# Moving the high terms of gelu(h) times ln_w from VectorE to ScalarE in the seven-product blocks

**Profiler page.** How to read it: one execution, slowest core, us unless ns; L and a number is a source line. 1 busy time by engine, 2 the same in 40 slices (tenths; PEclk the granted TensorE clock), 3 DMA queues, 4 the chain that set the end, 5 groups by cost and what they waited for, 6 DMA issues and landing times.

```text
span 1869.1 us, 27343 instructions; the slowest of 8 cores (1859.5 to 1869.1 us)
## 1 busy us (share of the span) xinstructions
PE 1798.9 (96%) x10138; PEld 994.6 (53%) x10138; DVE 1263.4 (68%) x1925; ACT 565.7 (30%) x738; POOL 34.4 (2%) x67
## 2 busy tenths in 40 slices
PE   7289999999999999999999899999999999999999
PEld 3144444444444444444445677567764777567764
DVE  6888846677678675478773777657774777655653
ACT  0379752133033321022230233313331233313320
POOL 0000000000000000000000000000000000000000
PEclk9589999999999999999999999999999999999999
DMA  9955595300543007400202001220112001110002
GB/s 302 337 173 179 182 281 169 114 1 1 147 158 102 1 1 230 153 12 23 68 12 102 23 23 55 75 75 1 46 46 104 33 23 57 36 68 1 1 1 79
DMA packets 54867, 163.35 MB, mean 87 GB/s; under 512 B 6224, under 2 KB 20688, under 8 KB 52816
## 3 DMA queue, kind: packets, MB, share of 16 engines
q1 hardware_dynamic: 45664, 128.57, 21.4%
q0 software_dynamic: 9072, 33.03, 5.0%
HBM read 130.12 MB, written 31.46 MB: 86 GB/s over the span
## 4 chain that ended last, share of the span: by engine, by line
PE 85%; DVE 5%; DMA 4%; DVEq 2%; issue 2%; ACT 1%; SPq 1%; ACTq 0%; POOLq 0%
PE FB L721 21%; PE FB L870 10%; PE PB L870 9%; PE PB L672 9%; PE PB L827 8%; PE FB L687 6%; PE FB L672 6%; PE PB L687 6%; PE PB L743 3%; PE FB L616 2%; DMA WF<-wf 2%; PE PB L783 1%; PE FB L743 1%; DMA XE<-x 1%; DMA out<-XE 1%
## 5 line engine op out<-in xcount | busy, mean ns | idle before, releaser
L721 PE MATMUL FB<-LT,QF 128*128 128x512 f16 x2048 | 447.4, 379 | 0.3 <-DVE XE L1058 0.2
L721 PEld LDWEIGHTS FB<-LT,QF 128*128 128x128 fp8e4 x2048 | 200.2, 98 | 242.1 <-issue 1.2
L827 PE MATMUL PB<-QP,G 128*128 128x512 fp8e4 x1024 | 222.0, 379 | 0.0
L482 ACT ACTIVATE GTQ<-FB 128x512 f32<-128x512 f32 x128 | 76.0, 594 | 350.8 <-PE FB L721 236.1
L672 PE MATMUL PB<-QP,GG 128*128 128x512 fp8e4 x768 | 177.8, 379 | 0.9 <-DVE GG L1304 0.9
L687 PE MATMUL FB<-QP,GG 128*128 128x512 fp8e4 x768 | 167.4, 379 | 0.0
L827 PEld LDWEIGHTS PB<-QP,G 128*128 128x128 f16 x1024 | 100.1, 98 | 120.5 <-issue 0.6
L870 PE MATMUL PB<-LTW,QF 128*128 128x256 f16 x1024 | 120.4, 276 | 4.9 <-DVE C L1506 4.9
L687 PEld LDWEIGHTS FB<-QP,GG 128*128 128x128 f16 x768 | 74.8, 98 | 88.8
L1079 DVE SCALAR_TENSOR_TENSOR XE<-U,small,XE 128x1024 f32<-128x1024 f32 x29 | 37.2, 1283 | 123.8 <-DMA XE<-x 122.4
L672 PEld LDWEIGHTS PB<-QP,GG 128*128 128x128 f16 x768 | 75.0, 98 | 83.0 <-issue 1.4
(11 more groups left out here) (228 smaller groups left out, 2135.2 us busy)
## 6 DMA issues: line engine op xcount, KB each, us to landing
XR<-wp SPq DMA_DIRECT2D x64, 512.0 KB, 5.2
XR<-x SPq DMA_DIRECT2D x48, 512.0 KB, 5.4
XE<-x POOLq DMA_DIRECT2D x32, 512.0 KB, 3.8
out<-XE POOLq DMA_DIRECT2D x31, 512.0 KB, 2.9
WF<-wf SPq DMA_DIRECT2D x15, 1024.0 KB, 31.0
blocks<-TR SPq DMA_DIRECT2D x28, 512.0 KB, 2.7
XR<-blocks SPq DMA_DIRECT2D x112, 128.0 KB, 3.0
XS<-x SPq DMA_DIRECT2D x12, 512.0 KB, 12.7
```

The lines of the kernel that those rows point to most:

```text
L482: scalar.activation(out=GT(c), in_=F[j % 4], func=AF.Gelu, scale=1.0 / LS(b)).then_inc(a_gelu, 1)
L721: last = tensor.matmul(out=F[j % 4], lhsT=QF[:, j, 128 * d:128 * d + 128], rhs=LT[:, s, d, :], start=(d == 0 and s == 0), stop=(d == 7 and ...
L827: last = tensor.matmul(out=P[tg % 2][:, 512 * hh:512 * hh + 512], lhsT=G[:, j, s, 128 * tg:128 * tg + 128], rhs=QP[:, j, 512 * hh:512 * hh ...
```

**Starting point.**

| what | us |
|---|---|
| timed runs | 1868.56, 2082.68, 2152.18 |
| profiled execution, its own time | 1870.69 |
| span of its slowest core | 1869.1 |
| spans of the eight cores | 1859.5 to 1869.1 |
| busy: TensorE matmul, VectorE, ScalarE | 1798.9 (96%), 1263.4 (68%), 565.7 (30%) |

**Task.**

```python
def absmean(W):                    # weights become -1, 0 or 1
    gamma = mean(abs(W)) + 1e-6
    return sign(W / gamma) * minimum(round(abs(W / gamma)), 1.0)

x = x + attention(layernorm(x), w_qkv, w_o)          # 16 x 2048 x 1024
n = layernorm(x)
h = gelu(einsum('btd,hd->bth', n, absmean(W_fc)))    # h: 4096 wide
h = layernorm(h) * ln_w + ln_b
out = x + einsum('bth,dh->btd', h, absmean(W_proj))
```

**Change tried.** In blocks 4 to 7 the high term of each tile, gelu(h) times ln_w rounded to fp16, is formed by ScalarE as a Copy with a scale, directly behind the gelu of that half. ScalarE waits for its own gelu first, and for TensorE's release of the buffer, as VectorE did. Two new semaphores, `a_h1` and `a_h2`, tell VectorE of the high terms; it goes straight to the low terms. The order of everything else is kept. Block 3, which also calls `hi_of` of VectorE, is not changed.

```diff
--- before.py
+++ after.py
@@ -234,7 +234,7 @@
         p_p1 = sem("p_p1"); p_p2 = sem("p_p2"); p_p3 = sem("p_p3"); p_p4 = sem("p_p4")
         p_p5 = sem("p_p5"); p_p6 = sem("p_p6"); p_p7 = sem("p_p7")
         a_c1 = sem("a_c1"); a_c5 = sem("a_c5"); a_c6 = sem("a_c6")
-        a_g1 = sem("a_g1"); a_g21 = sem("a_g21"); a_g22 = sem("a_g22"); a_q1 = sem("a_q1"); a_q2 = sem("a_q2")
+        a_g1 = sem("a_g1"); a_h1 = sem("a_h1"); a_h2 = sem("a_h2"); a_g21 = sem("a_g21"); a_g22 = sem("a_g22"); a_q1 = sem("a_q1"); a_q2 = sem("a_q2")
         v_c11 = sem("v_c11"); v_c12 = sem("v_c12"); v_c22 = sem("v_c22")
         v_g1 = sem("v_g1"); v_g2 = sem("v_g2"); v_x1 = sem("v_x1"); v_x2 = sem("v_x2"); v_w1 = sem("v_w1"); v_w2 = sem("v_w2")
 
@@ -528,6 +528,17 @@
                                               scale=r1[:, g:g + 1], bias=nb1[:, g:g + 1]).then_inc(a_l4, 1)
                 scalar.preload_act_table(AF.Gelu)
 
+            def hi_of(b, o, j, src):
+
+                at_all = 32 * (b - NF) + o
+                if (at_all - 4) % 32 == 31:
+                    scalar.wait_ge(p_proj, 4 * (NF + (at_all - 4) // 32) + 2)
+                else:
+                    scalar.wait_ge(p_qa, at_all - 3 - (at_all - 4) // 32)
+                return scalar.activation(out=GG[:, o % 4:5 + j:4 + j - o % 4, 0, :],
+                                         in_=src.rearrange("p (h t) -> p h t", h=2), func=AF.Copy,
+                                         scale=lnw[:, j:j + 1])
+
             halves = lambda bank: bank.rearrange("p (i t) -> p i t", i=2)
             for b in range(NF + 1, NB):
                 for s in range(8):
@@ -565,10 +576,17 @@
                     scalar.wait_ge(v_c11, n + 1)
                     scalar.wait_ge(v_c12, n + 1)
                     scalar.activation(out=C1, in_=C1, func=AF.Gelu, scale=1.0 / LS(b)).then_inc(a_g1, 1)
+                    scalar.wait_ge(a_g1, n + 1)
+                    hi_of(b, 4 * s, tile_of(4 * s), C1[:, 0, :])
+                    hi_of(b, 4 * s + 1, tile_of(4 * s + 1), C1[:, 1, :]).then_inc(a_h1, 1)
 
                     scalar.wait_ge(p_p4, n + 1)
                     scalar.activation(out=C2[:, :, 0:256], in_=a_bank, func=AF.Gelu,
                                       scale=1.0 / LS(b)).then_inc(a_g21, 1)
+                    scalar.wait_ge(a_g21, n + 1)
+                    scalar.wait_ge(a_g22, n + 1)
+                    hi_of(b, 4 * s + 2, tile_of(4 * s + 2), C2[:, 0, :])
+                    hi_of(b, 4 * s + 3, tile_of(4 * s + 3), C2[:, 1, :]).then_inc(a_h2, 1)
                 scalar.wait_ge(v_x1, n + 1)
                 scalar.activation(out=C1, in_=C1, func=AF.Square).then_inc(a_q1, 1)
                 scalar.wait_ge(v_x2, n + 1)
@@ -1455,9 +1473,7 @@
                 def terms(s, half, C):
 
                     o = 4 * s + 2 * half
-                    hi_of(b, o, tile_of(o), C[:, 0, :])
-                    hi_of(b, o + 1, tile_of(o + 1), C[:, 1, :])
-                    vector.drain()
+                    vector.wait_ge(a_h2 if half else a_h1, 8 * (b - NF - 1) + s + 1)
                     lo_of(o, tile_of(o), C[:, 0, :])
                     return lo_of(o + 1, tile_of(o + 1), C[:, 1, :])
 
```

**Effect.** The edit hardly moved the run time (+0.22%).

| | before | after |
|---|---|---|
| median of the timed runs, us | 1869.24 | 1873.32 |
| ratio after to before, 95% interval | | 1.0022 (1.0012 to 1.0031) |
| span of the profiled execution, slowest core, us | 1869.1 | 1871.8 |
| spans of the eight cores, mean, us | 1864.8 | 1868.7 |
| busy VectorE, ScalarE, us | 1263.4, 565.7 | 1209.0, 650.0 |

The median of before is now that of 14 runs. Some runs of either kernel had one die at a lower granted clock (2082.68 and 2152.18 us among the three times shown earlier); the ratio leaves them out.

The account below looks back on a forecast made before the run. TensorE was taken to bound the changed blocks. Seven steps without slack at 0.4 us gave 2.8 us, ordinary steps 0 to 0.1 us each, in sum about +3 us on the kernel before: 1873 us, range 1866 to 1884.

Parts of the forecast that it names:

- The sign and the mechanism: Blocks 4 to 7: slower by about 3 us, because the first half's chain from gelu of C1 to the projection's matmuls lengthens.
- the term for the ordinary steps: Ordinary steps: chain has about 0.5 us to spare, less some 0.15 us for the signal; each loses 0 to 0.1 us.
- The term for the seven steps: First step of four blocks and middle step of three, slack already gone: 0.4 us each, 7 x 0.4 = 2.8 us.
- TensorE bounds these blocks, so VectorE's relief buys nothing.: Changed blocks: TensorE waited for VectorE's low terms only 2.4 us in all; VectorE losing 1.76 us per step gains nothing.
- ScalarE cannot start sooner than VectorE did, since it waits for its own gelu.: High terms of C1 on ScalarE: the pair cannot begin before about 1307.6; VectorE's began at 1307.59.
- Two Copies take 1.1 to 1.2 us, and the low terms come 0.4 us late.: First half's chain: two Copies take 1.1 to 1.2 us instead of 0.88; low terms start near 1308.95, 0.4 us later.
- The second half's terms cost nothing.: Terms of C2: a product and two projections come before them, so they cost nothing; gelu of C2 1.2 us later is harmless.
- the base taken: Whole kernel before: profile's span 1869.1 us, 1870.7 us for that execution, 1868.6 us for the best timed one.
- The strongest way to a slower end: Copies do not overlap, over 0.7 us each; low terms 0.8 us later, all 32 steps wait 0.4 us or more: +13 us, 1883 us.

**Why the prediction was right in kind and short in size.**

The prediction was 1873 us, about +3 us: TensorE's wait for the first half's terms grows in seven steps, and the others lose almost nothing. The sign and the mechanism held. The step that failed is the term for the ordinary steps, put at 0 to 0.1 us each and at next to nothing in the sum: 21 of them lost 2.4 us together, the largest part of the loss. The term for the seven steps, 2.8 us, was too large: 2.2 us on the core looked at, 1.9 us in the mean of eight.

The main cause of the outcome, 1873.32 us against 1869.24, ratio 1.0022 (1.0012 to 1.0031): ScalarE forms the two high terms of `C1`, the first pair of tiles of a step, in 1.33 us where VectorE took 0.88, and since VectorE waits for both, its low terms start 2.64 us behind the start of the gelu instead of 2.19. That chain ends at the projection matmuls of TensorE, which is the limit, and it had 0.37 us to spare in ordinary steps and nothing in some others. With the change undone for `C1` only, the ratio to the kernel before was 0.9996 (0.9986 to 1.0006); with it undone for `C2` only, 1.0033 (1.0020 to 1.0045), its extra over the whole change being 2.0 us at the starts of blocks, where TensorE waits for one of VectorE's sums; with the whole change but VectorE told after the first of the two Copies, 0.9995 (0.9986 to 1.0005).

- *TensorE bounds these blocks, so VectorE's relief buys nothing.* Right. VectorE lost 54 us of work and no time came back. With only the high terms of `C2` moved, which takes half of that work away and leaves the chain alone, the kernel took 0.9996 of the time before.
- *ScalarE cannot start sooner than VectorE did, since it waits for its own gelu.* Right: it started 1.21 us behind the start of the gelu, VectorE had started 1.23 us behind it. Waiting on its own result left 0.15 us between the end of the gelu and the Copy, so being "behind its gelu" on the same engine saved next to nothing of the hand-over (VectorE had waited 0.17 us for ScalarE), and the signal to VectorE, 0.10 us, replaced the 0.08 us between VectorE's own high and low terms.
- *Two Copies take 1.1 to 1.2 us, and the low terms come 0.4 us late.* The Copies took 1.33 us and the delay was 0.45 us. The estimate came from an activation of 0.63 us, a gelu with a constant scale; the Copy reads its scale from a column of `lnw` and took 0.71 us. The Trainium skill, "ScalarE: Activation LUTs", section "What ACT_TABLE_LOAD costs", gives 186 ns + 0.833 ns for each element with immediate scale and bias, about 93 ns more for each pointer operand, and 93 ns of overlap between neighbours. An estimate by that page is 0.71 us for one and 1.32 us for two, and the trace agrees (0.714 us median, 1.33 us).
- *Seven steps without slack (the first of each of four blocks, and a middle one in three of them) lose 0.4 us each, 2.8 us in all.* Too much. The kernel before had waited in only five of the seven on the core looked at. The three middle steps, with waits of 0.65 us there, lost 0.46 us each (19.94 to 20.40), but the three ways into a next block that can be compared lost 0.39, 0.23 and 0.19 us, since there the kernel before had waited 0.25, 0.19 and 0 us. In front of the first block's projection neither kernel waits. Together that is 2.2 us on this core; in the mean of eight cores it is 1.9 us (1.35 and 0.5).
- *Ordinary steps lose 0 to 0.1 us each.* The size of one was right, and here the prediction failed: the sum took them as nearly free, since "about +3 us" holds at most 0.2 us beside the 2.8 of the seven steps. Each of 21 lost 0.09 us (19.13 to 19.22), two of them a further 0.3, in all 2.4 us, the largest term. The slack was 0.52 us from the end of the low terms to the matmuls, of which 0.15 is the signal; a delay of 0.45 eats 0.37 and leaves 0.08.
- *The second half's terms cost nothing.* Right: with those alone moved, the steps were 19.13 and 19.94 us, those of before.
- *1873 us, range 1866 to 1884.* The time of 1873.32 us lies on it, in part because two errors cancel: the base taken, about 1870 us, was 0.8 us above the median of before, and the sum of +3 us was 1.1 us below the measured +4.1 us. Even that sum is luck in part, since one term was 0.6 to 0.9 us too large and the other over 2 us too small. The kernel before itself had a median of 1869.24 us in this series and 1871.30 us in that of the experiments, half the size of the loss apart. The sum, and not the time, is what can be judged at this size; it had the sign and the mechanism, and held two terms wrongly sized.
- *The strongest way to a slower end, a delay of 0.8 us in every step.* The case did not come, but its shape is real: with one Copy more in the chain, so that the low terms start 3.51 us behind the gelu, each ordinary step took 20.08 us and the kernel 1905.92 us (1.0183, 1.0167 to 1.0198). Those steps grew by 0.86 us over the changed kernel, as much as the chain, so beyond the slack what is added to this chain is added to each of 28 steps.

**What to carry to other kernels.**

When work moves from a busy engine to an idle one, cost the chain from its input to the bottleneck's next instruction, not the engines' shares: here 54 us of VectorE's time was worth nothing and 0.45 us of latency was worth 4 us. Write the slack of the ordinary case as a number, subtract the signal, and multiply what is left over by the count before calling it free. And where a pair is handed over, a signal after the first member lets the next engine overlap the second: with that alone added to the change, the ratio to the kernel before was 0.9995 (0.9986 to 1.0005) instead of 1.0022 (1.0012 to 1.0031), each in its own series of runs.

**What the runs showed of the hardware that I had not expected.**

A wait of ScalarE on its own last result costs nearly what a wait of another engine does: 0.15 us from the end of the gelu to its Copy (1307.15 to 1307.30), against 0.17 us to VectorE's multiplication in the kernel before (1307.42 to 1307.59). And an activation of 128x512 from SBUF takes 0.714 us with its scale in a column of SBUF, against 0.63 us for the gelu of the same shape with a constant scale. The two differ in function and in the type written too (fp16 against fp32), so that the scale's column is the cause was not tested by itself.
